# First four row tiles of x loaded as four transfers from two queues, ahead of all other loads

### What does this kernel compute?

```python
x = x + _L0_attn_ref(_layernorm(x), L0_attn_W)
x = x + _L0_xattn_ref(_layernorm(x), ctx_2048, itok, W_kvc, W_dq, W_uq, W_qr, W_uk, W_kr, W_uv, W_o)
x = x + _L0_ffn_ref(_layernorm(x), w1, w2, w3)

# _L0_attn_ref: scan over the 8 layers
def layer(h, w):
    hq = _quant_act(h)        # s = 127 / (max|h| + eps) per row; round(h * s) / s
    wq = _quant_weight(w)     # scale = mean|w| + eps; clip(round(w / scale), -1, 1) * scale
    return jnp.einsum('bsh,oh->bso', hq, wq)
# start of _L0_xattn_ref
    kv_c = kv @ W_kvc
```

### Which lines change?

The two transfers of 256 KB that loaded groups 0 and 1 of x from SyncE's queue become four of 128 KB, one for each tile. Tiles 0 and 2 are issued first on SyncE's queue, tiles 1 and 3 first on ScalarE's queue, ahead of the context and the key-side weights. Each of the first two groups is now waited for as two arrivals. Groups 2 and 3 are loaded as before.

```diff
+        def load_tile(queue, i):
+            queue.dma_start(xs[:, i, :], x[P * i:P * (i + 1), :]).then_inc(x_in[i // G], 16)
+
         @block.sync
...
-            load_x(0)
-            load_x(1)
+            load_tile(sp, 0)
+            load_tile(sp, 2)
             for l in range(4):
                 load_stack(l)
...
         @block.scalar
         def _(act):
+            load_tile(act, 1)
+            load_tile(act, 3)
             act.dma_start(ctx_T, ctxT).then_inc(keyside_in, 16)
             act.dma_start(wkvc[:], w_kvc).then_inc(keyside_in, 16)
...
             for g in range(2):
-                dve.wait_ge(x_in[g], 16)
+                dve.wait_ge(x_in[g], 32)
                 statistics(range(G * g, G * g + G))
```

### What did one profiled run look like?

The page is one execution under the profiler, slowest core; times in us unless marked ns, Lnnn a source line. Parts: engine busy times, 40 slices in busy tenths (PEclk is TensorE's granted clock), DMA queues, the critical chain, the costliest instruction groups (busy, mean ns, idle before and its releaser), DMA issues.

```text
span 241.5 us, 4162 instructions
## 1 busy us (share of the span) xinstructions
PE 208.2 (86%) x1568; PEld 144.1 (60%) x1568; DVE 176.6 (73%) x445; ACT 115.7 (48%) x228; POOL 36.3 (15%) x82
## 2 busy tenths in 40 slices
PE   7658977887989976899889999998999879769994
PEld 2445443455667754586767876977787737325553
DVE  1766978788997287689586779899978487565552
ACT  2456886554757367264363621034340555754330
POOL 2004602321011000304121030011303030000000
PEclk9998999999999999999999999999999999999999
DMA  7999400450000000000000000000000000000022
GB/s 207 391 330 401 197 0 0 135 227 0 4 0 0 3 0 0 3 0 0 3 1 4 0 0 3 0 3 0 0 4 0 3 0 0 0 0 3 0 84 89
DMA packets 5987, 12.64 MB, mean 52 GB/s; under 512 B 880, under 2 KB 3696, under 8 KB 5456
## 3 DMA queue, kind: packets, MB, share of 16 engines
q1 hardware_dynamic: 4336, 10.29, 11.7%
q10 hardware_dynamic: 1632, 2.10, 2.9%
HBM read 11.34 MB, written 1.05 MB: 51 GB/s over the span
## 4 chain that ended last, share of the span: by engine, by line
PE 53%; DVE 21%; ACT 15%; issue 7%; DMA 2%; DVEq 0%; SPq 0%; POOL 0%
PE bank L1302 11%; PE bank L1331 7%; PE bank L1356 6%; PE bank L1272 4%; PE bank L1286 4%; ACT above_magic L385 4%; PE bank L1374 4%; PE bank L1193 4%; PE bank L1235 3%; DMA xs<-x 2%; PE bank L1178 2%; DVE peak L743 2%; PE bank L1321 2%; ACT arena_u L424 2%; DVE arena_o L822 2%
## 5 line engine op out<-in xcount | busy, mean ns | idle before, releaser
L385 ACT ACTIVATE above_magic<-bank,round_factor 128x256 f32<-128x256 f32 x56 | 23.5, 472 | 24.6 <-DVE round_factor L761 24.5
L1331 PE MATMUL bank<-absorbed_values,arena_u 128*128 128x256 f32 x128 | 30.0, 381 | 0.0
L1193 PE MATMUL bank<-stack_w,rows_T 128*128 128x256 f16 x144 | 21.6, 278 | 6.7 <-DVE rows_T L767 3.0
L743 DVE TENSOR_REDUCE peak<-bank 128x2 f32<-128x512 f32 x28 | 19.1, 683 | 9.2 <-PE bank L1193 9.0
L1331 PEld LDWEIGHTS bank<-absorbed_values,arena_u 128*128 128x128 f32 x128 | 23.6, 190 | 2.9
L1356 PE MATMUL bank<-rows_T,stack_w 128*128 128x512 f16 (+1 forms) x96 | 22.1, 379 | 3.5 <-DVE arena_u L897 2.4
L645 POOL TENSOR_TENSOR arena_u<-arena_u,srec 128x1024 f32<-128x1024 f32 x8 | 15.2, 1905 | 63.7 <-DVE srec L850 63.7
L1193 PEld LDWEIGHTS bank<-stack_w,rows_T 128*128 128x128 f16 x144 | 12.2, 98 | 16.5 <-DVE rows_T L767 7.7
L619 POOL TENSOR_TENSOR floor_product<-peak_floor,round_factor 128x2 f32<-128x2 f32 x28 | 8.4, 302 | 84.0 <-DVE round_factor L761 74.3
L429 ACT COPY arena_u<-bank 128x512 f32<-128x512 f32 x16 | 9.3, 582 | 20.8 <-PE bank L1321 20.8
L1272 PE MATMUL bank<-latent_qT,wqr 96*128 96x256 f32 x64 | 17.2, 391 | 2.0 <-DVE arena_o L822 1.6
(11 more groups left out here) (131 smaller groups left out, 383.2 us busy)
## 6 DMA issues: line engine op xcount, KB each, us to landing
arena_a<-w_attn SPq DMA_DIRECT2D x8, 256.0 KB, 8.8
arena_o<-w_o SPq DMA_DIRECT2D x2, 1024.0 KB, 16.6
arena_k<-w SPq DMA_DIRECT2D x1, 1408.0 KB, 6.2
arena_k<-w_ukqT SPq DMA_DIRECT2D x1, 1280.0 KB, 10.2
xs<-x SPq DMA_DIRECT2D x4, 256.0 KB, 9.2
out<-xs SPq DMA_DIRECT2D x8, 128.0 KB, 1.8
arena_k<-w SPq DMA_DIRECT2D x1, 640.0 KB, 6.8
row_high<-seg ACTq DMA_DIRECT2D x1, 512.0 KB, 9.7
```

The lines of the kernel that those rows point to most:

```text
L385: last = nc.scalar.activation(above_magic[:, i, :], src, ACT.Identity, scale=round_factor[:, i:i + 1], bias=MAGIC)
L743: nc.vector.tensor_reduce(peak[:, t], src, axis=AX.X, op=ALU.max, apply_absolute_value=True).then_inc(peaked[g], 1)
L1193: last = nc.tensor.matmul(tile_product(i), rows_T[:, i, n * P:(n + 1) * P], stack_w[:, q, n // parts, :], start=n == 0, stop=n == parts * ...
L1331: last = nc.tensor.matmul(bank(7)[:, 0:D], probs_T[i % 2][:, P * m:P * (m + 1)], absorbed_values[:, i // 2, m, :], start=m == 0, stop=m == ...
```

### How fast was the old version?

| | us |
|---|---|
| times of 3 runs | 246.37, 246.65, 242.66 |
| median | 246.37 |
| profiled execution, its own time | 243.32 |
| span of the profiled execution | 241.5 |

### What was predicted before the run?

Three chains side by side bound the first 13 us, then a dependent chain through all layers; x's gain of 0 to 0.2 us and TensorE's 0.85 us loss sum to about +0.7, about 247.0 us; range mostly the earlier spread, 242.66 to 246.65.

### Faster or slower?

The kernel now needs 2.3% more time.

The changed kernel took 247.75 us (median of 4 runs, 246.92 to 250.24) against 244.51 us for the kernel before, run beside it: 1.0233 times as long, 95% interval 1.0143 to 1.0324. Measured once more, beside runs of before of its own, it was 1.0198 times, 1.0127 to 1.0270. The ratios leave out executions that took over 1.5% more than the fastest of their kernel, here 246.37 and 246.65 us of the kernel before, which is why 1.0233 is more than the quotient of the two medians, 1.013. The changed kernel is slower, by about 2%, while 0.3% was forecast (247.0 against 246.37 us). The profiled execution took 247.6 us, its span 245.8 us against 241.5, at a mean granted TensorE clock of 0.972 against 0.993.

The account below looks back on a forecast made before the run.

Parts of the forecast that it names:

- x's chain gains 0 to 0.2 us: VectorE's statistics, first 13 us: variances about 1 us sooner, but ScalarE's square root only at 7.8 to 8.0 us.
- the loss is on TensorE's side with 0.65 us of slack: TensorE's key product, totals and warming matmuls end at 13.0 us instead of 11.54; first turn at 12.19 loses 0.85 us.
- it is kept to the end: After the first turn, a dependent chain through all layers: most of the 0.85 us loss expected to remain.
- the key-side loads come 1.5 us later: ScalarE's queue: four key-side transfers behind 256 KB of x, delayed 0.75 + 0.71 = 1.5 us, 1 to 2.2 open.
- the rival of no slowdown: Key-side loads under 0.65 us later, 0.2 us gain and an earlier rounding carry through: 245.8 us; no chance given.
- the clock is only a side risk of 1 to 3 us: TensorE idle of 3 us instead of 1.54 could lower its granted clock for a stretch, adding 1 to 3 us.

### Why the forecast of the small loss was wrong

**The main cause.** Two transfers of x, 256 KB, ahead of the key-side loads on ScalarE's queue make these land late, and TensorE's first product, the layer totals, the warming matmuls and the first transpose stand behind them in order. The product started at 12.08 us instead of 8.85, the first transpose at 16.19 instead of 12.19, a VectorE step of the ninth layer step at 40.83 instead of 36.52, and the span ended 4.3 us later. Putting 256 KB of unused data in the same place of the kernel before, with x loaded as before, made it take 1.0204 times as long (1.0141 to 1.0268), against 1.0198 times for the change on the same chip. With all four tiles of x on SyncE's queue the ratio was 0.9979 (0.9922 to 1.0037), though four of its ten executions, at 248.0 to 251.1 us, are outside that ratio and unexplained.

**That x's chain gains 0 to 0.2 us: right.** The first half of x was in by 4.4 us at the latest (four statistics without a gap from 3.63 us), sooner than the 5.2 forecast, and it bought 0.14 us at the square root (7.86 instead of 8.00 us), since ScalarE's two issues pushed its table load from 4.65 to 5.84 us and the layer sum ahead of the root started at 7.24 instead of 7.07 us.

**That the loss is on TensorE's side with 0.65 us of slack, and that it is kept to the end: right.** The first transpose lost 4.00 us and the span 4.3. The prediction followed only the key product there. The 16-bit identity that the first transpose reads stands in the same queue, and landed at 14.3 us instead of 9.6; when the product was freed of the last key-side load and started at 9.44 us, the transpose waited for the identity until 14.80.

**That the key-side loads come 1.5 us later: this step failed.** They were 3.2 us later in the first profile (12.08 against 8.85 us) and 2.4 us in a second one (11.25), beyond the 1 to 2.2 us left open; the rival of no slowdown wanted less than 0.65. The estimate priced the 256 KB ahead by the time that 256 KB of x had taken, as if the loads behind were issued in time and kept their pace. Neither held: they were issued 0.9 us later, behind the two new issues. And their tail ran beside `w_ukqT`, a load of 1280 KB on SyncE's queue whose packets are large: from 10 to 11 us each queue moved 46 packets, SyncE's 0.41 MB and ScalarE's 0.02 MB. With `w_ukqT` held back until the key-side loads were in, the last of them landed at 10.2 us instead of 12.0 and 11.2, and the ratio was 1.0063 (1.0007 to 1.0119). So 1.0 to 1.85 us of the delay go with the sharing that the estimate left out. The other 1.4 us are near the estimate of 1.5, but they hold the later issues as well as the bytes ahead, and no run takes these apart. The Trainium skill, on its page "DMA: Bandwidth & Descriptors", section "Queues, rings and completion order", says that each DMA engine goes round its queues packet by packet. The trace agrees in that microsecond, with equal packets and twenty times the bytes; in others the counts lay further apart, as from 7 to 8 us with 138 and 101.

**That the clock is only a side risk of 1 to 3 us: it belonged in the sum.** TensorE idled 5.64 us before the key product instead of 1.54, and the granted clock from 6.6 to 17 us was 0.67 instead of 1.00. The product took 2.08 us instead of 1.13 and the warming run 2.11 instead of 1.58, 1.5 us together. The first transpose then adds up in us: 3.23 for the load, 0.95 for the product and 0.6 for what follows it, less 0.65 of slack, about 4.1 against the 4.00 seen. The Trainium skill, on its page "TensorE: Matmul & The Clock Gate", section "What's actually happening", has the engine fall back to 1.2 GHz when idle and return to 2.4 when busy; the trace agrees, with 0.50 from 9 to 15 us after the idle, and 1.00 from 15.5 us with TensorE busy since 12.08. The larger part of the loss isn't the clock: among executions timed together, at an equal mean clock of 0.986 the spans were 244.7 us with the change and 241.3 to 241.8 before, and at the next level 2.5 to 3.1 us apart. All executions there had mean spans of 246.4 and 241.7 us. So 2.5 to 3.4 of those 4.7 us are there at equal clock, and the 1.3 to 2.2 left go with the lower clock, inside the 1 to 3 us that the prediction kept out of its sum. With one execution of the changed kernel at each level this stays rough. Twelve more warming matmuls brought the ratio to 1.0093 (1.0034 to 1.0151), but that interval overlaps the one of the change, and in the one profile the product still ran at the lower level.

**The median came out near the forecast by luck.** 247.0 us was forecast and 247.75 measured, but with one more run of it the median of the kernel before was 244.51 us instead of 246.37: its times lay at 242.4 to 242.7 and 246.4 to 246.7. The forecast difference was 0.6 us, the measured one 3.2 us by medians.

### What carries over to other kernels?

A transfer put ahead of others is paid by every transfer behind it in that queue; find for each of them the engine that waits for it and its slack (here 0.65 us), before counting what the early one brings. Here two of them counted, the last key-side load and the identity. The delay isn't only the bytes ahead: the loads behind are also issued later (here 0.9 us), and a load that runs beside another queue's large packets can get as many packets and few bytes (here 0.02 MB against 0.41 in a microsecond). And where the early data feed a step that stands behind something else (here a sum behind a table load), all but 0.14 us of a gain of 3 us is lost.

### What did the runs show of the hardware beyond what was expected?

- Beside the 1280 KB load `w_ukqT` the two queues of the changed kernel got near equal numbers of packets, not of bytes: 77 and 70 from 9 to 10 us, 46 and 46 from 10 to 11 us, the latter with 0.41 and 0.02 MB. With one queue held, the other rose from 0.05 to 0.28 MB in the microsecond from 9 to 10 us.
- The same idle of TensorE was followed by different clocks. All the kernels below idled 2.09 us before the second turn of the stack. The kernel before then had the lower level from 17 to 20 us, the changed one from 22 to 29 us, and that with all of x on SyncE's queue had 1.00 from 17 to 24 us. That the earlier idle of 5.64 us has a part in the longer stretch is not shown.
- The key product entered at the full clock (1.13 us) after 2.82 us of idle in one kernel, with all of x on SyncE's queue, and at the lower level (2.07 us) after 2.58 us in another, where it waited for its own inputs alone.
- Executions of one kernel differ by their granted clock: the kernel before had spans of 240.8 to 243.0 us at mean clocks of 0.993 to 0.977 among seven timed together. With twelve more warming matmuls six of ten executions had a mean clock of 0.986 or 0.993, although the profiled one still entered the key product at the lower level after 3.26 us of idle.
